# Context loads on ScalarE's queue, six context slots, an unrolled first batch and three maxima through TensorE

## The chip, the cores and the metric

The program runs on one core of a Trainium2 chip. The metric is the device time of one execution in microseconds (us). The engines named are PE (TensorE), DVE (VectorE), ACT (ScalarE), POOL (GpSimd) and SP (SyncE). Each works through its own instructions in order, and semaphores order them against each other.

## The reference

Inputs are x (2, 1024, 2048), a context ctx (2, 2048, 2048), a weight (2048 x 2048), a bias, 64 centroids and an assignment of each output column to a centroid. All is fp32. What is computed:

```python
x = x + matmul(fake_quant(layernorm(x)), fake_quant(ctx))     # each batch: 1024 x 2048 times 2048 x 2048
n = layernorm(x)
dots = softmax(n @ centroids.T / 0.1)
hits = dots > 0.01
dense = n @ weight.T + bias
x = x + where(any(hits, 1)[:, None] & any(hits, 0)[assignments][None, :], dense, 0)
```

## The kernel before

Rows (tokens) are columns of the on-chip result XY: it is held transposed, 16 tiles of 128 features by 2048 tokens. Batch 0 is tokens 0 to 1023.

**Batch 0, attention.** Row tiles of x (128 tokens, 1 MB) come in through `load_x` (L253) into a ring of four tiles. DVE takes their statistics (`stats` L730, `variance` L741), ACT takes the root (`root` L479), DVE inverts it (`inverse_root` L745) and writes the quantized tile as bytes (`to_u8` L763). PE turns it over (`transposes` L1169), and ACT copies the two halves out of PSUM as fp16 (`place_q1T` L484). A context tile T (128 features by 2048, two halves of 512 KB) comes in through `load_ctx` (L262) into one staging buffer RC, and ACT quantizes each half into a slot (`quant_ctx` L495, activation L503). There are four slots in batch 0 and two in batch 1. PE multiplies (`attention` L1198, matmul L1186), and DVE adds the product onto the x that `load_xT` (L271) brought into XY (`add_group` L771, instruction L777).

The first four context tiles are done in quarters, as pairs of row tiles arrive (`quarter` L1190, PEEL = 4): quarter (n, r) is context tile n by row pair r. The other twelve run in steps of two (`step0`), a hardware loop of two steps per pass with one step peeled off at either end, in which the row tiles of batch 1 are quantized as well.

**Queues.** All loads are issued by SP, in program order: x and context loads alternate, and a context load waits for the quantization of the same half of the tile before. While SP waits there, the x loads behind it wait too.

**Between the batches** DVE takes the largest centroid of each partition (L925), POOL reduces it over partitions (`partition_all_reduce` L421), and DVE and ACT split the centroids into two fp16 parts. Only then does DVE read the mean of batch 0 and start to centre it (`centre` L808, instruction L810) beside the attention of batch 1. ACT squares each centred tile (`square` L515, instruction L525), and POOL sums the squares (`add_square` L423, instruction L433). On ACT the squares stand in one order with the context quantizations (`squares0`, `next_ctx`). POOL stores the mean by a DMA of its own before it starts to sum (`save_mean` L390), and the standard deviation after (`save_std` L397, DMA L400).

**Between attention and the dense product** the same happens for batch 1 and for the first two weight tiles: `max_w` (L973, reduction L975), `over_partitions` on POOL (L385, instruction L388), `scale_w` (L969), `high_w` on ACT (L626), `low_w` on DVE (L977). DVE centres batch 1 in between (`centre1` L983). The second of the two all-reduces stands between POOL's sums of squares (j == 4). After the last square DVE joins two partial sums (L1072), PE sums them over partitions (`variance` L1224), and the dense product goes on.

From weight tile 2 on, a loop on all engines works through 14 weight tiles; it uses `over_partitions` too.

Of the kernel before, what the change touches and what calls it, by code (L numbers as in the profile page):

```python
# [39 lines left out]
def bass_xattn_ffn(nc, x, xT, ctx_t, params, w_t, cent_t, bias_t, assign_b, out_t):  # L40
# [15 lines left out]
    with ExitStack() as ctx:  # L56
# [3 lines left out]
        def sem(name):  # L60
# [93 lines left out]
        rdiag = TT[1].rearrange("p (t m) -> p t m", m=P)  # L154
        rs = sb("rs", [P, 5, MT], F32)
# [16 lines left out]
        def spot(t):  # L172
            return t % 3 if t < MT else 2 * (1 - t % 2)

        (x_in0, x_in1, c_in0, c_in1, par_in, xt_in0, xt_in1, misc_in, asg_in, cent_in, w_in0, w_in1, stats_in, stats_saved,
         stored0, stored1) = [sem(n) for n in (
            "x_in0 x_in1 c_in0 c_in1 par_in xt_in0 xt_in1 misc_in asg_in cent_in w_in0 w_in1 stats_in stats_saved "
            "stored0 stored1").split()]
        x_in, c_in, w_in, stored = [x_in0, x_in1], [c_in0, c_in1], [w_in0, w_in1], [stored0, stored1]
# [18 lines left out]
        waited = sem("waited")  # L198
        low_zero, sums_ready, byte_sums, shift_step, mcol_ready, true_ready = [
# [13 lines left out]
        qb_bank = [5, 5, 0, 1]  # L213

# [37 lines left out]
        def _(sp):  # L252
            def load_x(t, s):  # L253

                wait(sp, u8_ready, t - XR + 1)
                apart(sp, t)

                wait(sp, x_in[s], 8 * (t - s))
                apart(sp, t)
                sp.dma_start(xs(t), x[bass.ts(t, P), :].rearrange("p (h m) -> p h m", h=2)).then_inc(x_in[s], 16)  # L260

            def load_ctx(T):  # L262
                for h in range(2):

                    wait(sp, q2_ready, 2 * T - 1 + h)
                    sp.dma_start(ctx_f[h], ctx_all[T, h]).then_inc(c_in[h], 16)

            ctx_all = ctx_t.rearrange("b n h p k m -> (b n) h p k m")
# [9 lines left out]
            for j in range(PEEL):  # L278
                load_x(2 * j, 0)
                load_x(2 * j + 1, 1)  # L280
                if j == 0:
                    load_ctx(0)
                if j < PEEL - 1:
                    load_ctx(j + 1)
                if j == PEEL - 2:
                    load_xT(0, 0, 0)
                    load_xT(0, 1, 1)
            for n in range(2, PEEL):
                load_xT(0, n, n % 2)
            load_x(MT, 0)  # L290
            load_x(MT + 1, 1)
# [6 lines left out]
            def feed0(i, s, rows=True, last=False):  # L298
                load_ctx(2 * i + 2)
                if rows:  # L300
                    load_x(MT + i + 2, s)
                if not last:
                    load_ctx(2 * i + 3)
                if not last:
                    for p in range(2):
                        load_xT(0, 2 * i + 2 + p, p)

            load_x(MT + 2, 0)
            feed0(1, 1)
            with sp.Fori(1, MT // 2 - 1) as j:  # L310
                for s in range(2):
                    feed0(2 * j + s, s)
            feed0(MT - 2, 0, rows=False)
            feed0(MT - 1, 1, rows=False, last=True)
            load_ctx(NT + 1)

            wait(sp, tp_ready, 2 * MT)
            sp.dma_start(TT[0], cent_t.rearrange("p k c -> p (k c)")).then_inc(cent_in, 16)

# [1148 lines left out]
```

## Time and profile before

| | |
|---|---|
| median of 3 runs | 1065.47 us (1063.75 to 1067.26) |
| profiled execution | 1066.8 us, span 1064.8 us |
| mean granted TensorE clock | 0.964 of full speed |
| PE busy | 960.6 us (90%) |
| DVE / ACT / POOL busy | 623.2 / 287.3 / 184.7 us |
| stages by the trace | first quarter 24.7; quarters end 73.4; batch 1 begins 159.5; weight part begins 323.3; dense loop from about 480 |

The time to account for is that in which PE is idle or waits for others: nearly all of it lies in the first 480 us. In the rows below a line begins with its start and its length in us; in brackets stands how long the engine was idle before it, and what ended that.

### The profile page before, as it was taken

The numbers are of one execution on the slowest core, as the hardware profiler recorded it, in microseconds if no ns is written. First come the engines' busy times: TensorE is split into PE (matmuls) and PEld (weight loads), VectorE is DVE, ScalarE is ACT, GpSimd is POOL, SyncE is SP. The second block draws the span as 40 slices with busy tenths as digits, with TensorE's granted clock in tenths as the row PEclk, the third lists the DMA queues.
The fourth block names the chain that finished last, engine by engine and source line by source line (L and its number), as shares of the span: only waits on it lengthen the run. The fifth ranks groups of instructions, "written<-read, shape, count | busy, mean of one in ns | idle before, by whom it ended". The sixth has DMA issues, their size and how long they took to land.

```text
span 1064.8 us, 14128 instructions
## 1 busy us (share of the span) xinstructions
PE 960.6 (90%) x5220; PEld 466.4 (44%) x5220; DVE 623.2 (59%) x928; ACT 287.3 (27%) x289; POOL 184.7 (17%) x106
## 2 busy tenths in 40 slices
PE   1889998698887558979999999999999999999998
PEld 1664443244354225634444444444444444444443
DVE  6976545395996499868854344355254353443433
ACT  3546673455433153422201101101011011011000
POOL 1024331563332276700000000000000000000000
PEclk9999998898998888989999999999999999999999
DMA  8959863564531000102301201111011021010000
GB/s 310 323 198 317 314 219 105 172 203 154 208 108 40 22 18 1 50 40 72 117 30 59 69 20 69 34 55 69 20 69 59 30 69 59 30 59 30 20 30 30
DMA packets 32500, 103.82 MB, mean 98 GB/s; under 512 B 5584, under 2 KB 5584, under 8 KB 30288
## 3 DMA queue, kind: packets, MB, share of 16 engines
q1 hardware_dynamic: 32336, 103.32, 27.6%
q8 instruction: 24, 0.39, 0.2%
q0 software_dynamic: 128, 0.02, 0.1%
q14 instruction: 12, 0.10, 0.1%
HBM read 86.53 MB, written 16.79 MB: 97 GB/s over the span
## 4 chain that ended last, share of the span: by engine, by line
PE 71%; DVE 11%; issue 9%; ACT 4%; POOL 3%; DMA 1%; DVEq 1%; SPq 0%; ACTq 0%; POOLq 0%
PE ps L1355 19%; PE ps L1356 19%; PE ps L1357 19%; PE ps L1186 14%; DVE XY L856 4%; POOL acc L433 3%; DVE RX L851 2%; ACT XY L493 2%; DVE XY L810 1%; DMA RC<-in_ctx_t 1%; DVE XY L777 1%; PE ps L1231 1%; ACT RX L525 1%; ACT RQ L503 1%; DVE RX L820 1%
## 5 line engine op out<-in xcount | busy, mean ns | idle before, releaser
L1355 PE MATMUL ps<-XY,R 128*128 128x512 f16 x1024 | 391.0, 382 | 22.6 <-DVE R L979 20.3
L1356 PE MATMUL ps<-XY,R 128*128 128x512 f16 x1024 | 390.8, 382 | 0.0
L1357 PE MATMUL ps<-XY,R 128*128 128x512 f16 x1024 | 390.4, 381 | 0.0
L1125 DVE TENSOR_TENSOR acc<-acc,RQ 128x512 f32<-128x512 f32 x63 | 43.4, 689 | 248.5 <-ACT acc L674 248.5
L674 ACT ACTIVATE acc<-ps,rsel,osc 128x512 f32<-128x512 f32 x63 | 48.6, 777 | 475.1 <-PE ps L1357 440.8
L1355 PEld LDWEIGHTS ps<-XY,R 128*128 128x128 f16 x1024 | 100.8, 98 | 144.0 <-DVE R L979 13.6
L1357 PEld LDWEIGHTS ps<-XY,R 128*128 128x128 f16 x1024 | 100.8, 98 | 122.6 <-issue 3.2
L1356 PEld LDWEIGHTS ps<-XY,R 128*128 128x128 f16 x1024 | 100.7, 98 | 119.6 <-issue 2.8
L1186 PE MATMUL ps<-R,RQ 128*128 128x512 f16 x512 | 118.4, 393 | 23.0 <-ACT RQ L503 15.1
L388 POOL PARTITION_ALL_REDUCE wst<-wst x16 | 8.5, 534 | 505.0 <-DVE wst L975 469.7
L1186 PEld LDWEIGHTS ps<-R,RQ 128*128 128x128 f16 x512 | 51.0, 101 | 89.9 <-issue 24.7
L1186 PE MATMUL ps<-XY,RQ 128*128 128x512 f16 (+1 forms) x320 | 62.2, 359 | 14.8 <-ACT XY L493 8.8
L777 DVE SCALAR_TENSOR_TENSOR XY<-ps,cst,XY 128x512 f32 (+1 forms) x64 | 46.1, 746 | 49.9 <-PE ps L1186 49.4
L433 POOL TENSOR_TENSOR acc<-acc,RX 128x1024 f32<-128x1024 f32 x24 | 65.8, 2742 | 50.3 <-issue 32.8
L503 ACT ACTIVATE RQ<-RC,par,cst 128x1024 uint8<-128x1024 f32 x48 | 57.6, 1233 | 18.3 <-DMA RC<-in_ctx_t 16.6
L1186 PE MATMUL ps<-XY,RX 128*128 128x512 f16 (+1 forms) x320 | 57.5, 336 | 0.0
L810 DVE TENSOR_TENSOR XY<-XY,RX 128x1024 f32<-128x1024 f32 (+1 forms) x32 | 53.3, 1712 | 0.0
L525 ACT ACTIVATE RX<-XY 128x1024 f32<-128x1024 f32 (+1 forms) x32 | 33.6, 1054 | 67.4 <-POOL acc L433 45.7
L1186 PEld LDWEIGHTS ps<-XY,RQ 128*128 128x128 f16 x320 | 33.3, 106 | 41.2 <-ACT XY L493 9.2
L856 DVE TENSOR_TENSOR XY<-RX,XY 128x1024 f32 (+1 forms) x28 | 49.7, 1774 | 0.2 <-ACT XY L530 0.2
L1128 DVE TENSOR_TENSOR RQ<-RQ,acc 128x512 f32<-128x512 f32 x63 | 43.6, 692 | 6.6
L1112 DVE SCALAR_TENSOR_TENSOR RQ<-RQ,RX 128x512 f32<-128x512 f32 x64 | 44.3, 692 | 2.2
(170 smaller groups left out, 845.6 us busy)
## 6 DMA issues: line engine op xcount, KB each, us to landing
RC<-in_ctx_t SPq DMA_DIRECT2D x64, 512.0 KB, 4.7
XY<-in_x SPq DMA_DIRECT2D x16, 1024.0 KB, 7.5
XY<-in_xT SPq DMA_DIRECT2D x32, 512.0 KB, 6.4
out_t<-RQ SPq DMA_DIRECT2D x64, 256.0 KB, 2.3
RC<-in_w_t SPq DMA_DIRECT2D x8, 1024.0 KB, 5.0
R<-in_w_t SPq DMA_DIRECT2D x8, 1024.0 KB, 5.2
RX<-row_stats SPq DMA_DIRECT2D x1, 2048.0 KB, 8.4
RX<-in_cent_t SPq DMA_DIRECT2D x1, 512.0 KB, 3.9
```

Of the source, the lines that this page charges most:

```text
L433: pool.tensor_tensor(acc0[:, :], acc0[:, :], TT[s], ALU.add).then_inc(accp_ready, 1)
L503: act.activation(q2_low[slot][:, KH * h:KH * (h + 1), :], ctx_f[h], ACT.Identity, scale=col(INV_S2), bias=par[:, 3:4]).then_inc(q2_ready, 1)
L525: act.activation(TT[s], XY[:, j, b * MB:(b + 1) * MB], ACT.Square).then_inc(sq_ready, 1)
L674: act.activation(t_out[g % 2], ps[banks[s][g]][:, :], ACT.Identity, scale=osc[:, s, :], bias=bcol(o)).then_inc(masked_ready, 1)
L777: dve.scalar_tensor_tensor(out=yv, in0=ps[bank][:, :], scalar=col(S12T), in1=yv, op0=ALU.mult, op1=ALU.add).then_inc(y_ready, 1)
L810: dve.tensor_tensor(v, v, MR, ALU.subtract).then_inc(xc_ready, 1)
L856: dve.tensor_tensor(XYh[:, j, (2 * b + 1) * MB:(2 * b + 2) * MB], XN[s], XYh[:, j, 2 * b * MB:(2 * b + 1) * MB], ALU.subtract).then_inc(lo ...
L1112: dve.scalar_tensor_tensor(out=u, in0=u, scalar=1.0 / XN_SCALE, in1=mean_std[:, 1, g * G:(g + 1) * G], op0=ALU.mult, op1=ALU.mult).then_in ...
L1186: last = pe.matmul(acc, qt[:, k, :], q1T(b, k)[:, m], start=(k == 0 and not frac), stop=(k == NK - 1))
L1355: pe.matmul(acc, w_hi[s][:, k, :], hi, start=(k == 0), stop=False)
L1356: pe.matmul(acc, w_hi[s][:, k, :], lo, start=False, stop=False)
L1357: return pe.matmul(acc, w_lo[s][:, k, :], hi, start=False, stop=(k == NK - 1))
```

## The change

Six parts, all outside the dense loop.

1. `load_ctx` moves from SP to ACT. It is called at the end of `quant_ctx`, after both halves, for the next tile; SP keeps x, xT, weights and stores.
2. SP issues the x tiles one after the other, each held back only by its ring place (a semaphore for each of the four places). xT of batch 0 is interleaved with them; the first eight tiles of xT of batch 1 are issued as soon as all rows are quantized.
3. Six context slots in batch 0 in place of four; POOL clears two more.
4. The order of the first pairs changes on ACT (place the rows before the next context tile), on PE (next pair's transposes earlier) and on DVE (one addition later). PE reads its branch flag ahead of the first transposes.
5. The loop over steps of batch 0 is written out on all engines.
6. The maximum over partitions of the centroids and of weight tiles 0 and 1: DVE puts the 128 values on a diagonal, PE multiplies it by a matrix of 1/2048, which gives every partition all 128 values, DVE takes the maximum of them and multiplies by 2048.

```diff
+        slots = [RQ[:, 0:2 * D], RQ[:, 2 * D:4 * D], RX[:, 4 * D:6 * D], RX[:, 6 * D:8 * D], xq[:, :].bitcast(U8), RX[:, 2 * D:4 * D]]
+        peaks = xu8[:, 0:4 * P].bitcast(F32)
+        peak_bank = [7, 2, 2]
...
 @block.sync
-            for j in range(PEEL):
-                load_x(2 * j, 0)
-                load_x(2 * j + 1, 1)
-                if j == 0:
-                    load_ctx(0)
-                if j < PEEL - 1:
-                    load_ctx(j + 1)
...
+            for t in range(2 * PEEL):
+                load_x(t)
+                if t >= PEEL:
+                    load_xT(0, t - PEEL, t % 2)
+            load_x(MT)
+            load_x(MT + 1)
...
+            for t in range(MT + 2, 2 * MT):
+                for p in range(2):
+                    n = 2 * (t - MT) + p
+                    load_xT(0, n, p)
+                load_x(t)
...
+            wait(sp, u8_ready, 2 * MT)
+            for n in range(NT // 2):
+                load_xT(1, n, n % 2)
             wait(sp, attn_ready, NT * GB)
+            for n in range(NT // 2, NT):
+                load_xT(1, n, n % 2)
...
 @block.gpsimd
-            pool.partition_all_reduce(wst[:, 2, 1:2], wst[:, 2, 0:1], P, bass.bass_isa.ReduceOp.max).then_inc(call_ready, 1)
...
-            over_partitions(0, 0)
             save_mean(1)
             for j in pool_tiles:
-                if j == 4:
-                    over_partitions(1, 1)
                 add_square(1, j, j % 2, first=(j == 0))
...
 @block.scalar
+            def load_ctx(T):
+                for h in range(2):
+                    wait(act, q2_ready, 2 * T - 1 + h)
+                    apart(act, T)
+                    act.dma_start(ctx_f[h], ctx_all[T, h]).then_inc(c_in[h], 16)
...
             def quant_ctx(T, slot, free, more=True):
...
+                if more:
+                    load_ctx(T + 1)
...
+            root(0, 0, 2)
             for j in range(PEEL):
-                root(2 * j, 0, 2)
-                if j < PEEL - 1:
-                    quant_ctx(j + 1, j + 1, 0)
                 place_q1T(0, 2 * j, 2 * j, spot(2 * j))
                 place_q1T(0, 2 * j + 1, 2 * j + 1, spot(2 * j + 1))
+                root(2 * j + 2, 0, 2 if j < PEEL - 1 else 1)
+                quant_ctx(j + 1, j + 1, 0)
...
+            for i in range(1, MT):
+                if i < MT - 1:
+                    root(MT + i + 1, 1 - i % 2)
+                refill(2 * i + 4)
+                place_q1T(1, MT + i - 1, i - 1, spot(MT + i - 1))
+                refill(2 * i + 5)
+                byte_sum(MT + i - 1, i - 1, 1 - i % 2)
...
 @block.vector
+            def peak_diagonal(slot):
+                n = (slot + 1) % 3
+                dve.wait_ge(peak_step, 3 * n + 1)
+                dve.tensor_scalar(peaks, ident[:, :], wst[:, slot, 0:1], None, ALU.mult).then_inc(peak_ready, 1)
+            def peak_everywhere(slot):
+                n = (slot + 1) % 3
+                dve.wait_ge(peaks_out, n + 1)
+                dve.tensor_reduce(wst[:, slot, 1:2], ps[peak_bank[n]][:, P:2 * P], AX.X, ALU.max).then_inc(peak_step, 1)
+                dve.wait_ge(peak_step, 3 * n + 2)
+                dve.tensor_scalar(wst[:, slot, 1:2], wst[:, slot, 1:2], float(D), None, ALU.mult).then_inc(peak_step, 1)
...
 @block.tensor
+            def peak_rows(n):
+                pe.wait_ge(peak_ready, n + 1)
+                pe.matmul(ps[peak_bank[n]][:, P:2 * P], onesN[:, :], peaks, start=True, stop=True).then_inc(peaks_out, 1)
...
                 quarter(0, 0, frac)
                 quarter(1, 0, frac)
                 query_sums(0)
+                next_pair(1)
+                quarter(0, 1, frac)
+                quarter(1, 1, frac)
                 quarter(2, 0, frac)
+                next_pair(2)
+                quarter(2, 1, frac)
+                query_sums(1)
                 for n in range(3):
-                    quarter(n, 1, frac)
+                    quarter(n, 2, frac)
                 quarter(3, 0, frac)
                 quarter(3, 1, frac)
+                next_pair(3)
+                quarter(3, 2, frac)
...
-                attention(1, 0, 0, 0, frac, between=lambda: mean(0, 6, 0))
+                attention(1, 0, 0, 0, frac, between=lambda: (peak_rows(0), mean(0, 6, 0)))
...
-            logits0(mid=lambda: mean(1, 3, 0))
+            logits0(mid=lambda: (peak_rows(1), mean(1, 3, 0)))
...
+            dense(0, 0, mid={NK // 2: lambda: peak_rows(2)})
+            dense(0, 1)
```

## Rows read from the trace of the kernel before

**Rows 1.** Page: the chain by engine; the context quantization: busy, mean ns, idle before
```profile
PE 71%; DVE 11%; issue 9%; ACT 4%; POOL 3%; DMA 1%; DVEq 1%; SPq 0%; ACTq 0%; POOLq 0%
...
L503 ACT ACTIVATE RQ<-RC,par,cst 128x1024 uint8<-128x1024 f32 x48 | 57.6, 1233 | 18.3 <-DMA RC<-in_ctx_t 16.6
```
**Rows 2.** Windows: stretch, length, busy us (x instructions) per engine, PEclk, DMA, GB/s
```profile
100.00:125.00 25.00, 25.00 (x129) 11.83 (x128) 15.39 (x37) 16.24 (x18) 7.57 (x4) 1.00 0.91 314
...
450.00:1065.00 615.00, 603.01 (x2807) 272.92 (x2805) 297.63 (x456) 78.59 (x80) 7.79 (x14) 0.99 0.14 51
```
**Rows 3.** Timeline of the quarters: start, length, instruction, idle before
```profile
15.00 1.35 DVE L768 TENSOR_SCALAR xu<-XY,vst 128x2048 uint8<-128x2048 f32 x1
...
19.07 4.11 ACT L493 ACTIVATE XY<-ps,cst 128x1024 f16<-128x1024 uint8 x4
...
24.72 3.57 PE L1186 MATMUL ps<-XY,RQ 128*128 128x256 f16 x16 [6.02 <-issue]
...
29.40 1.35 DVE L768 TENSOR_SCALAR xu<-XY,vst 128x2048 uint8<-128x2048 f32 x1
...
39.37 1.35 DVE L768 TENSOR_SCALAR xu<-XY,vst 128x2048 uint8<-128x2048 f32 x1
...
73.41 1.89 PE L1186 MATMUL ps<-XY,RQ 128*128 128x512 f16 x8
```
**Rows 4.** Context loads issued between 75 and 150 us: issue ns, landing us
```profile
L266 SPq DMA_DIRECT2D RC<-in_ctx_t x23: 327/334/354, 79.0 to 149.4; - x23
...
DMA to landing us min/median/max: 3.4/4.8/5.7
```
**Rows 5.** Timeline of POOL around its all-reduces
```profile
171.97 0.38 POOL L421 PARTITION_ALL_REDUCE wst<-wst  x1 [8.89 <-issue]
...
195.42 4.83 POOL L433 TENSOR_TENSOR acc<-acc,RX 128x1024 f32<-128x1024 f32 x2 [15.76 <-issue]
...
352.00 4.84 POOL L433 TENSOR_TENSOR acc<-acc,RX 128x1024 f32<-128x1024 f32 x2 [10.08 <-issue]
362.89 0.38 POOL L388 PARTITION_ALL_REDUCE wst<-wst  x1 [6.05 <-issue]
370.27 3.97 POOL L433 TENSOR_TENSOR acc<-acc,RX 128x1024 f32<-128x1024 f32 x1 [7.00 <-issue]
...
408.43 1.08 POOL L400 DMA_DIRECT2D row_stats<-rs  x1 [12.35 <-DVE rs L843]
...
410.30 0.27 POOL L465 TENSOR_TENSOR asg_f<-asg_f,asg_n 128x16 f32<-128x16 f32 x1
```
**Rows 6.** Timeline from the end of batch 0 into batch 1
```profile
159.47 3.61 PE L1186 MATMUL ps<-R,RQ 128*128 128x512 f16 x16
...
176.25 2.35 DVE L810 TENSOR_TENSOR XY<-XY,RX 128x1024 f32<-128x1024 f32 x2
...
207.66 0.75 DVE L777 SCALAR_TENSOR_TENSOR XY<-ps,cst,XY 128x512 f32 x1 [12.11 <-PE ps L1186]
...
229.12 4.50 DVE L810 TENSOR_TENSOR XY<-XY,RX 128x1024 f32 x2
...
237.46 4.50 DVE L810 TENSOR_TENSOR XY<-XY,RX 128x1024 f32 x2
```
**Rows 7.** Timeline of DVE and PE through the weight part
```profile
323.32 2.28 DVE L975 TENSOR_REDUCE wst<-RC 128x1 f32<-128x2048 f32 x1
325.66 3.78 PE L1219 MATMUL ps<-RX,onesN 128*128 128x512 f32 x4 [7.06 <-POOL RX L413]
...
337.54 5.46 DVE L810 TENSOR_TENSOR XY<-XY,RX 128x1024 f32<-128x1024 f32 x4
...
363.30 0.15 DVE L913 TENSOR_SCALAR wst<-wst 128x1 f32<-128x1 f32 x1 [15.24 <-POOL wst L388]
...
397.26 1.23 DVE L1072 TENSOR_TENSOR RX<-RX,acc 128x1024 f32<-128x1024 f32 x1
...
406.16 1.66 DVE L840 TENSOR_SCALAR RX<-ident,rs 128x128 f32<-128x128 f16 x8
```

More of the change, by code:

```diff
@@ L198, in bass_xattn_ffn @@
         waited = sem("waited")
+        peak_ready, peaks_out, peak_step = [sem(n) for n in "peak_ready peaks_out peak_step".split()]
         low_zero, sums_ready, byte_sums, shift_step, mcol_ready, true_ready = [
@@ L252, in _, with load_x @@
         def _(sp):
-            def load_x(t, s):
+            def load_x(t):
                 wait(sp, u8_ready, t - XR + 1)
[L256 to L268, printed above, removed]
+                wait(sp, x_in[t % XR], 16 * (t // XR))
+                sp.dma_start(xs(t), x[t * P:(t + 1) * P, :].rearrange("p (h m) -> p h m", h=2)).then_inc(x_in[t % XR], 16)
             xT_v = xT.rearrange("(n p) m -> n p m", p=P)
@@ L377, in _ @@
             pool.memset(zeros16[:, :], 0.0).then_inc(consts, 1)
-            for region in (RQ[:, 0:2 * D], RQ[:, 2 * D:4 * D], RX[:, 4 * D:6 * D], RX[:, 6 * D:8 * D]):
+            for region in slots:
                 pool.memset(region.bitcast(F32), 0.0).then_inc(low_zero, 1)
@@ L620, in _ @@
             highs0(NT // 8, 0)
-            next_ctx(NT - 1, 1)
+            next_ctx(NT - 1, 1, more=False)
             highs0(NT // 8, 1)
@@ L1243, in batch0, with next_pair @@
             def batch0(frac):
+                def next_pair(r):
+                    for s in range(2):
+                        transposes(2 * r + s, s, spot(2 * r + s))
                 quarter(0, 0, frac)
@@ L1269, in batch0 @@
                 query_sums(3)
-                def step0(i, s, last=False):
-                    attention(0, 2 * i, 0, 2 * s, frac)
-                    transposes(MT + i - 1, 1 - s, 2 * s)
-                    attention(0, 2 * i + 1, 1, 2 * s + 1, frac,
-                              between=(lambda: transposes(2 * MT - 1, 1, 0)) if last else None)
-                with pe.Fori(1, MT // 2 - 1) as j:
-                    for s in range(2):
-                        step0(2 * j + s, s)
-                step0(MT - 2, 0)
-                step0(MT - 1, 1, last=True)
+                for i in range(2, MT):
+                    attention(0, 2 * i, 0, 2 * i % len(slots), frac)
+                    transposes(MT + i - 1, (i - 1) % 2, spot(MT + i - 1))
+                    attention(0, 2 * i + 1, 1, (2 * i + 1) % len(slots), frac,
+                              between=(lambda: transposes(2 * MT - 1, 1, spot(2 * MT - 1))) if i == MT - 1 else None)
             def batch1(frac):
                 pe.wait_ge(q1_ready, 4 * MT)
-                attention(1, 0, 0, 0, frac, between=lambda: mean(0, 6, 0))
+                attention(1, 0, 0, 0, frac, between=lambda: (peak_rows(0), mean(0, 6, 0)))
                 attention(1, 1, 1, 1, frac)
@@ L1372, in query_rows @@
                 last.then_inc(qb_ready, 1)
-            logits0(mid=lambda: mean(1, 3, 0))
+            logits0(mid=lambda: (peak_rows(1), mean(1, 3, 0)))
             pe.wait_ge(wlo_ready, 1)
             pe.wait_ge(mu_ready, 2 * GB)
-            for g in range(GB):
-                dense(0, g)
+            dense(0, 0, mid={NK // 2: lambda: peak_rows(2)})
+            dense(0, 1)
             pe.wait_ge(wlo_ready, 2)
```

136 lines of the change are left out of this document (43 added, 93 removed).

## The prediction

> **What bounds the kernel now.** The chain of waits comes first: PE holds 71% of it, DVE 11%, and 9% is "issue", time in which the engine waited for nothing that the profile shows [rows 1]. The windows say where to look: from 450 us on PE is busy for 603.01 of 615 us, and in batch 0's loop for all of 25 [rows 2]. So the dense loop gives nothing, and a gain is one of the 92 us that PE idles or waits before 450 (104 of the span, less 12). The timelines of single engines then show three places. In the quarters the first pair of row tiles is quantized at 15.00, the second only at 29.40, the third at 39.37: the 10.0 between the last two is DVE's own cycle, the 14.4 before is x waiting on SP's queue behind a context load [rows 3]. Between the batches POOL stands idle for 8.89 before its all-reduce and 15.76 before its next sum, and DVE then 12.11 for PE [rows 5, 6]. In the weight part DVE stands 15.24 for an all-reduce, and POOL's own gaps are 10.08, 6.05 and 7.00 [rows 5, 7].
>
> **The quarters (parts 1, 2, 4).** Four x tiles now start at once, beside context 0. At the 314 GB/s of the loop's window [rows 2] 1 MB takes 3.3 us, so the first pair is late by 0 to 3.3; I take 2 (x 1 already came behind x 0), so it is quantized at 17. After that DVE's cycle of 10.0 sets the pace: 27, 37, and 47 plus three additions of 0.75 [rows 6] that stand in the way, 49.2. Context 3 is quantized when DVE has the statistics of that pair (48), two halves of 1.23 [rows 1]: 50.5. Quarters (3,0) and (3,1) follow, 1.8 each (half of the 3.61 of 16 matmuls twice as wide) [rows 6]: 54.1. Then the pair's transposes (about 0.9, an estimate), ACT's placing, 4.11 [rows 3], to 59.2, four quarters of 1.8 and about 1.2 of sums and transposes: 67.6. Before, it was 73.41 [rows 3]: gain 6. Bounds: nothing, if the first pair's delay and ACT's longer order eat it; 10, if there is no delay and the last placing follows the bytes at once. The early flag read is inside this: PE started 1.5 after the last placing (19.07 + 4.11 against 24.72) [rows 3].
>
> Here the Trainium skill speaks against the change. "DMA: Bandwidth & Descriptors", section "Issuing engines are not separate DMA queues", says that loads issued by several engines run on the same DMA engines and interleave, and that a second issuer saves only issue time. No row of before has a second issuer. By that rule alone this stage would gain 8 issues of 0.33 us or 2.7 us, as an estimate, and the kernel would take 1033; I keep 6, because what goes is a wait in SP's order and no bandwidth.
>
> **Batch 0's loop (parts 1, 3, 5).** PE needs a context tile each 7.17 us ((159.47 - 73.41) / 12) [rows 3, 6]. ACT's supply now runs in a ring: two halves 2.47 [rows 1], its own semaphore and the first issue about 0.5 (0.33 shown on SP, 1.08 for POOL's issue) [rows 4, 5], then the landing L, and again: s = L + 3.0. Before, the next first half was issued while the second was quantized; this 1.2 is what the move costs. L was 3.4 to 5.7, median 4.8 [rows 4], with x and xT ahead in the same queue. Now most of xT is issued during the quarters, so I take L = 4.1 and s = 7.1. Tile 4 is quantized at about 62, tile 15 at 62 + 11s, and PE wants that at 67.5 + 11 x 7.17 = 146.4; the loss is 11s - 84.4 where positive: 0 for L up to 4.6, 1.4 at 4.8, 11 at 5.7. ACT has the time: 16.24 of 25 busy [rows 2] is 9.3 in a step of 14.3, and four issues add 1.3 (4.3 by POOL's). What waits behind an ACT waiting for a landing is the placing of batch 1's rows, and behind that PE's transposes; six slots cover one such wait each step. On SP the context waits go; xT and x are held by ring places alone, and the first half of batch 1's xT, wanted 20 us later, by the last bytes. The written-out loop costs nothing while PE is full (25.00 of 25) [rows 2]; the two more clears are for tiles that are quantized 45 us later. Term: 0, between -11 and 0.
>
> **Between the batches (part 6).** Let E be batch 0's end (159.47 before). New chain: last addition and the reduction over the centroids to E + 2.1 (1024 elements, half of 2.28) [rows 7]; the diagonal 0.2 (1.66 / 8) [rows 7]; PE is in its first group until E + 3.6, and the matmul of 128 fp32 columns takes at most 0.5 (a quarter of 3.78 / 2) [rows 7]; six short DVE instructions at 0.2, to E + 5.4; the split on ACT and DVE and, beside it on PE, the mean (3.78 and its columns), to E + 8; mean column and start of centring E + 8.8. Before, E + 16.8 [rows 6]: 8.0 gained. DVE gains two instructions a maximum, PE 0.5; both are inside the chain.
>
> Next, POOL's 15.76 [rows 5]. Its sum needs no return from an all-reduce now, so ACT's squares and the context tiles between them no longer stand. Tile 7's centring began at 237.46 = E + 78. New: E + 8.8 and seven tiles; at DVE's shared pace of 8.34 (229.12 to 237.46) [rows 6] this is E + 67, at PE's 7.17 E + 59. PE sets it for the first three tiles and DVE after: E + 62, so 16 in all, between 11 and 19. The second half of batch 1 goes at DVE's pace; ACT's issues lie in its idle time there.
>
> **The weight part (part 6).** Let X be the end of the first reduction, 325.6. Centring began at X + 11.9 [rows 7]. New: diagonal, matmul, DVE's short instructions X + 2.2 (PE stands at this place anyway, 7.06 for POOL's sum) [rows 7], then the two splits, each about as long as the reduction: X + 6.9. 5.0 gained. Second maximum: DVE comes to it after four centrings (5.46), a copy, a reduction (2.28) and two centrings (2.35 to 4.50) [rows 6, 7], X + 18 to 20. PE does its matmul after 27 of the first dense group's, at 0.215 each (603.01 / 2807) [rows 2], so at X + 17.7 at the latest if the clock is full (the group began by X + 11.9 before), or 23.6 at half. I take no wait and the scale at X + 20; it was X + 38. 18 gained so far. Two more of POOL's sums now lie beside DVE's centrings, where a pair takes 4.50 instead of 2.35: 4 lost. The last join (397.26) comes 14 earlier, between 8 (all centrings slow) and 20. From it to the end nothing changes.
>
> **Sum.** 6 + 0 + 16 + 14 = 36 of the profiled execution's 1066.8 (span 1064.8 and 2.0 around it): 1030.8. It lies 0.12% above the median of 1065.47, so 1030 by the median.
>
> **Rivals.**
> *Supply from ACT.* With L = 5.7, the largest in the loop, batch 0 loses 11: 1041. The same mechanism is the way to slower: at L = 7.9 (s = 10.9) its loss is 36, and all is given back; at 9, 1077. For it: x tiles and context share the bandwidth, and the ring holds only two halves. Against: the median of 4.8 was had in a busier queue [rows 4].
> *POOL's gaps belong to its DMA issue.* Both long gaps follow `save_mean`'s DMA; less the plain return of 7.00 they leave 8.8 and 3.1 [rows 5]. If these stay, about 10 of the gain goes: 1040. Against: after the DMA at 408.43 a POOL addition ran at 410.30 [rows 5].
> *DVE and POOL slow each other.* POOL's earlier sums fall wholly onto DVE's work: 11 in place of 16, 8 in place of 14: 1041.
> *x comes no earlier, or PE comes late to the maxima.* Each gives back 6: 1036, inside the forecast's own range; both and the supply's 11, 1053.
>
> **How the numbers follow.** Forecast 0.55, 1030 with 1021 to 1037 of its own. Supply mildly short 0.12, POOL's DMA 0.08, contention 0.15 (1040 or so each), several together 0.05 (1053), supply at 7.9 or above 0.05 (slower). All terms at their better bounds give 1018; the range is 1018 to 1052. Within 0.3% (3 us, about what a measurement tells) is a narrow strip: faster 0.92, same 0.03, slower 0.05.
>
> **What would show it.** Right: bytes of pair 1 near 27, quarters over by 68, no context wait of PE in the loop, batch 1 from 153; no POOL gap over 2 us before its sums; centring 9 after E and 7 after X; DVE's wait at the second scale under 3; the dense loop as long as before. Wrong: PE waiting for ACT's quantization between 70 and 150, landings over 5, a gap before POOL's first sum without an all-reduce, or DVE waiting for PE's maximum.

## The result and the profile after

The changed kernel takes 1053.41 us (median of 4 runs, 1049.03 to 1055.35) against 1064.94 for the kernel before: a ratio of 0.9883 (95% interval 0.9848 to 0.9919). The forecast was 1030, its range 1018 to 1052. The profiled execution took 1049.03 us, with a span of 1047.2, 17.6 less than before; it is the fastest of the four, and by the medians the gain is 11.5. Line numbers from here on are those of the kernel that a fence names.

First the page: the shares of the chain, then the two queues.

```profile
PE 69%; DVE 16%; issue 5%; DMA 5%; ACT 3%; DVEq 1%; POOL 1%; ACTq 0%; SPq 0%; POOLq 0%
...
q1 hardware_dynamic: 23120, 69.76, 18.9%
q10 hardware_dynamic: 9216, 33.56, 9.5%
...
RC<-in_ctx_t ACTq DMA_DIRECT2D x64, 512.0 KB, 4.6
```

Beside [rows 1], "issue" fell from 9% to 5%, but DMA rose from 1% to 5% and DVE from 11% to 16%. Next the quarters, which answer to [rows 3]: DVE's and PE's timelines (start, length, instruction, idle before).

```profile
14.51 3.62 DVE L705 TENSOR_SCALAR vst<-mv 128x2 f32<-128x2 f32 x1
...
19.92 1.35 DVE L730 TENSOR_SCALAR xu<-XY,vst 128x2048 uint8<-128x2048 f32 x1
...
29.90 1.35 DVE L730 TENSOR_SCALAR xu<-XY,vst 128x2048 uint8<-128x2048 f32 x1
...
40.57 0.17 DVE L712 RECIPROCAL vst<-vst 128x2 f32<-128x2 f32 x1 [2.49 <-ACT vst L440]
...
41.97 1.35 DVE L730 TENSOR_SCALAR xu<-XY,vst 128x2048 uint8<-128x2048 f32 x1
...
55.69 1.35 DVE L730 TENSOR_SCALAR xu<-XY,vst 128x2048 uint8<-128x2048 f32 x1
```
```profile
29.08 1.22 PE L1171 MATMUL ps<-XY,RQ 128*128 128x256 f16 x5 [5.46 <-issue]
...
74.00 7.07 PE L1171 MATMUL ps<-XY,xq 128*128 128x512 f16 x32
...
81.57 7.07 PE L1171 MATMUL ps<-XY,RX 128*128 128x512 f16 x32
99.30 8.36 PE L1171 MATMUL ps<-XY,RQ 128*128 128x512 f16 x32 [10.67 <-DVE XY L739]
...
172.99 2.97 PE L1171 MATMUL ps<-R,RQ 128*128 128x512 f16 x13 [0.19 <-issue]
```

The quarters end at 74.00, as before (73.41), and batch 1 begins at 172.99 in place of 159.47. In between stands one wait of 10.67 us, which ACT's and DVE's timelines explain:

```profile
82.91 2.62 ACT L470 ACTIVATE RQ<-RC,par,cst 128x1024 uint8<-128x1024 f32 x2 [4.72 <-DMA RC<-in_ctx_t]
...
91.89 1.24 ACT L470 ACTIVATE RQ<-RC,par,cst 128x1024 uint8<-128x1024 f32 x1 [3.84 <-DMA RC<-in_ctx_t]
93.36 1.24 ACT L470 ACTIVATE RQ<-RC,par,cst 128x1024 uint8<-128x1024 f32 x1 [0.23 <-DMA RC<-in_ctx_t]
...
95.01 1.91 ACT L481 ACTIVATE cu<-xu 128x2048 uint8<-128x2048 uint8 x1 [0.41 <-ACT RQ L470]
```
```profile
97.15 1.35 DVE L730 TENSOR_SCALAR xu<-XY,vst 128x2048 uint8<-128x2048 f32 x1 [10.00 <-ACT cu L481]
98.41 2.72 DVE L739 SCALAR_TENSOR_TENSOR XY<-ps,cst,XY 128x512 f32<-128x512 f32 x4
```

Read them as a chain: context tile 7 lands late, ACT's byte sum (the sum of a row tile's quantized bytes, L481) stands behind it in ACT's order, DVE's next `to_u8` waits for the byte sum (it writes over the bytes being summed), four additions stand behind `to_u8` on DVE, and PE waits for the first of them, because its accumulators come free there. PE doesn't wait for the context tile that it is about to use: that is tile 6, quantized at 85.5 (82.91 + 2.62), while PE is busy with tile 5 until 88.6. The landings of the context loads (min/median/max) in the stretches 62 to 80 and 125 to 165, beside [rows 4]:

```profile
DMA to landing us min/median/max: 6.6/6.7/8.1
...
DMA to landing us min/median/max: 3.5/4.3/4.9
```

Last the two stages in which the maxima were moved, beside [rows 5 to 7]: POOL and DVE.

```profile
183.03 1.20 POOL L357 DMA_DIRECT2D row_stats<-true_mean  x1 [6.75 <-DVE true_mean L759]
185.01 1.03 POOL L388 COPY acc<-RX 128x1024 f32<-128x1024 f32 x1 [0.78 <-ACT RX L494]
186.20 2.35 POOL L394 TENSOR_TENSOR acc<-acc,RX 128x1024 f32<-128x1024 f32 x1 [0.16 <-ACT RX L494]
```
```profile
172.83 0.75 DVE L739 SCALAR_TENSOR_TENSOR XY<-ps,cst,XY 128x512 f32<-128x512 f32 x1 [3.15 <-PE ps L1171]
...
182.64 2.35 DVE L772 TENSOR_TENSOR XY<-XY,RX 128x1024 f32<-128x1024 f32 x2
...
346.53 0.28 DVE L878 TENSOR_REDUCE wst<-ps 128x1 f32<-128x128 f32 x1
...
379.92 1.23 DVE L1057 TENSOR_TENSOR RX<-RX,acc 128x1024 f32<-128x1024 f32 x1
```

POOL's gaps of 15.76, 10.08 and 7.00 are gone, centring begins 9.7 after the end of batch 0, DVE doesn't wait at the second scale (346.53), and the join stands 53.3 behind the first weight tile's maximum (71.7 before).

### The profile page after: what moved, and what is told of

It is laid out like the page before. It is cut to its first block, busy times and chain, and to the rows that moved or that the text cites. A ratio compares the mean times of both kernels' runs of the same rounds, so it can differ in the third digit from the quotient of the medians.

```text
span 1047.2 us, 13794 instructions
## 1 busy us (share of the span) xinstructions
PE 956.5 (91%) x5226; PEld 465.9 (44%) x5226; DVE 635.8 (61%) x937; ACT 289.1 (28%) x289; POOL 185.6 (18%) x105
## 4 chain that ended last, share of the span: by engine, by line
PE 69%; DVE 16%; issue 5%; DMA 5%; ACT 3%; DVEq 1%; POOL 1%; ACTq 0%; SPq 0%; POOLq 0%
PE ps L1339 19%; PE ps L1340 19%; PE ps L1341 19%; PE ps L1171 11%; DVE XY L818 4%; DMA RC<-in_ctx_t 4%; DVE XY L772 3%; DVE RX L813 2%; ACT XY L451 1%; DVE XY L739 1%; DVE RX L782 1%; DMA XY<-in_x 1%; ACT RQ L470 1%; PE ps L1221 1%; DVE R L964 1%
## 5 line engine op out<-in xcount | busy, mean ns | idle before, releaser
L1339 PEld LDWEIGHTS ps<-XY,R 128*128 128x128 f16 x1024 | 100.6, 98 | 129.6 <-issue 11.3
L1171 PE MATMUL ps<-R,RQ 128*128 128x512 f16 x512 | 116.1, 387 | 13.2 <-DVE XY L739 7.9
L1171 PEld LDWEIGHTS ps<-R,RQ 128*128 128x128 f16 x512 | 50.2, 100 | 78.6 <-DVE XY L739 13.2
L394 POOL TENSOR_TENSOR acc<-acc,RX 128x1024 f32<-128x1024 f32 x24 | 69.4, 2893 | 34.2 <-ACT RX L494 31.7
L1171 PE MATMUL ps<-XY,RQ 128*128 128x256 f16 (+1 forms) x256 | 48.1, 353 | 22.2 <-DVE XY L739 10.7
L739 DVE SCALAR_TENSOR_TENSOR XY<-ps,cst,XY 128x512 f32<-128x512 f32 (+1 forms) x64 | 45.5, 744 | 27.2 <-PE ps L1171 27.2
L470 ACT ACTIVATE RQ<-RC,par,cst 128x1024 uint8<-128x1024 f32 x44 | 52.9, 1234 | 28.5 <-DMA RC<-in_ctx_t 23.2
L772 DVE TENSOR_TENSOR XY<-XY,RX 128x1024 f32<-128x1024 f32 (+1 forms) x32 | 56.7, 1815 | 0.0
L1113 DVE TENSOR_TENSOR RQ<-RQ,acc 128x512 f32<-128x512 f32 x63 | 43.6, 692 | 6.6
L376 POOL TENSOR_TENSOR acc<-acc,XY 128x1024 f32<-128x1024 f32 x15 | 35.3, 2356 | 67.9 <-DVE XY L739 66.8
L1100 DVE TENSOR_TENSOR RQ<-RQ,RX 128x512 f32<-128x512 f32 x64 | 44.3, 692 | 2.2
```

The costliest lines, as they stand in the source:

```text
L394: pool.tensor_tensor(acc0[:, :], acc0[:, :], TT[s], ALU.add).then_inc(accp_ready, 1)
L470: act.activation(q2_low[slot][:, KH * h:KH * (h + 1), :], ctx_f[h], ACT.Identity, scale=col(INV_S2), bias=par[:, 3:4]).then_inc(q2_ready, 1)
L739: dve.scalar_tensor_tensor(out=yv, in0=ps[bank][:, :], scalar=col(S12T), in1=yv, op0=ALU.mult, op1=ALU.add).then_inc(y_ready, 1)
L772: dve.tensor_tensor(v, v, MR, ALU.subtract).then_inc(xc_ready, 1)
L1100: dve.tensor_tensor(u, u, mean_std[:, 0, g * G:(g + 1) * G], ALU.add).then_inc(y_step, 1)
L1171: last = pe.matmul(acc, qt[:, k, :], q1T(b, k)[:, m], start=(k == 0 and not frac), stop=(k == NK - 1))
```

## The experiments

All were compared with the kernel before on the same chip, whose median there lay between 1064.56 and 1068.90 us, so compare the ratios rather than the times. The stage times are those of each profile: the end of the quarters, the end of context tile 7's quantization on ACT, the mean step (two tiles) from tile 7 to tile 15 on ACT, and the start of batch 1, all in us.

| run | time | ratio (95%) | quarters | tile 7 | step | batch 1 |
|---|---|---|---|---|---|---|
| before | 1064.94 | 1 | 73.4 | 92.2 | 13.3 | 159.5 |
| after | 1053.41 | 0.988 (0.985–0.992) | 74.0 | 94.6 | 13.2 | 173.0 |
| e1 | 1034.23 | 0.969 (0.967–0.971) | 76.8 | 96.3 | 13.0 | 163.0 |
| e4 | 1080.01 | 1.013 (1.011–1.015) | 73.4 | 93.2 | 13.0 | 172.0 |
| e2 | 1049.75 | 0.983 (0.981–0.986) | 74.0 | 94.7 | 14.0 | 170.7 |
| e3 | 1049.01 | 0.984 (0.981–0.987) | 74.0 | 94.3 | 12.4 | 172.1 |
| e5 | 1051.56 | 0.987 (0.983–0.990) | 74.7 | 90.3 | 15.5 | 172.5 |
| e6 | 1052.54 | 0.987 (0.983–0.991) | 74.3 | 91.5 | 15.8 | 174.2 |
| e10 | 1053.21 | 0.985 (0.982–0.987) | 74.1 | 91.4 | 15.9 | 174.7 |
| e13 | 1050.40 | 0.988 (0.982–0.994) | 73.6 | 90.3 | 16.1 | 174.4 |
| e17 | 1050.77 | 0.982 (0.980–0.984) | 73.2 | 89.5 | 15.0 | 169.0 |
| e7 | 1048.10 | 0.983 (0.980–0.987) | 72.8 | 92.5 | 13.0 | 171.3 |
| e8 | 1049.08 | 0.982 (0.978–0.987) | 71.7 | 93.4 | 13.1 | 172.3 |
| e9 | 1048.99 | 0.983 (0.981–0.984) | 70.4 | 89.7 | 13.5 | 168.4 |
| e11 | 1054.94 | 0.987 (0.982–0.992) | 73.7 | 90.9 | 16.5 | 176.3 |
| e15 | 1051.35 | 0.986 (0.980–0.992) | 74.6 | 92.3 | 16.5 | 178.2 |
| e12 | 1085.68 | 1.017 (1.012–1.022) | 72.6 | 92.9 | 20.4 | 205.4 |
| e14 | 1037.23 | 0.975 (0.970–0.980) | 73.9 | 85.2 | 13.4 | 160.0 |
| e18 | 1038.60 | 0.974 (0.970–0.978) | 73.5 | 86.4 | 14.4 | 163.4 |
| e16 | 1035.92 | 0.968 (0.966–0.971) | 71.0 | 82.8 | 13.6 | 157.3 |

These are single profiles, and they differ by a few us where the code doesn't: e1's quarters are those of before and end 3.4 later. The granted clock was 0.5 there from 36.8 to 43.6, where it was 1.0 before, and the 32 matmuls from 38.06 took 6.38 us in place of 3.67. The twelve kernels with the startup of the change end the quarters between 72.6 and 74.7.

PE's own step is 14.35: in e14 it never waits between 73.92 and 160.02, and (160.02 − 73.92) / 6 = 14.35.

**Which part gives the gain: e1 and e4.** e1 puts part 6 alone into the kernel before; e4 takes part 6 alone out of the changed kernel.

```diff
 # e1: kernel before, with peak_diagonal, peak_rows, peak_everywhere for slots 2, 0, 1
-            over_partitions(0, 0)
-                if j == 4:
-                    over_partitions(1, 1)
 # e4: kernel after, with the three partition_all_reduce of before
```

> The kernel before with part 6 alone (three maxima through TensorE, none on GpSimd before the dense loop); loads, slots and order of batch 0 as before. Theory (the stages add up): the maxima gained 12.6 us between the batches and 18.4 in the weight part, and parts 1 to 5 lost 13.5 before batch 1; so this kernel ends batch 0 at 159.5 as before and takes about 1035 us (ratio 0.971). Rival (the maxima's gain is half a filling of time that the later batch 0 had opened): batch 1 and the weight part gain less from an earlier start, 1045 or more.

> The changed kernel with part 6 undone: the three maxima on GpSimd as before, parts 1 to 5 kept. Theory (the stages add up): batch 0 ends near 173 as in the changed kernel, and the 31 us of the maxima are lost: 1080 to 1084 (ratio 1.015). Rival (part 6 itself makes batch 0 late): batch 0 ends at 165 or earlier and the time is 1070 or less.

Both times came out as expected. The maxima alone give 33 us, more than the whole change; without them the rest costs 13. The stages of e1 did not: batch 1 begins at 163.0 and not at 159.5, by the later quarters, and from there to the end it takes 870.3 us (before 905.4, after 874.2), so part 6 alone gains 35 behind batch 0 and not 31.

**One wait of the loop at a time: e2, e3, e5, e6.** e2 puts the byte sum ahead of the second refill. e3 issues a half's load right behind that half's quantization. e5 lets xT follow the context in place of running ahead. e6 is e5 with e2.

```diff
 # e2
-                refill(2 * i + 5)
                 byte_sum(MT + i - 1, i - 1, 1 - i % 2)
+                refill(2 * i + 5)
 # e3, in the loop over halves of quant_ctx
+                    if more: load_half(T + 1, h)
 # e5, SP
+                load_x(t)
+                wait(sp, q2_ready, 2 * n)
                 for p in range(2): load_xT(0, n + p, p)
-                load_x(t)
```

> The changed kernel, with ScalarE's byte sum of a row tile moved ahead of the second context tile of the step (as it stood before the change). Theory A (order on ScalarE): DVE's 10.0 us for the byte sum and PE's 10.7 for DVE go; tiles 6 to 11 were there within 1 us of when PE would have wanted them, so batch 0 ends 9 to 11 earlier, near 163, and the time is about 1043 (ratio 0.980). Rival B (bandwidth: loads land in 7 to 8 us while x and xT run ahead on SP): PE then waits for the context tiles themselves, batch 0 ends 3 earlier at most, 1050.

> The changed kernel, with the load of each half of the next context tile issued right after the quantization of that half, in place of both after the second. Theory A (what the move costs is the 1.2 us by which each first half is issued later): each tile comes 1.2 us earlier, tiles 5, 6 and 7 together 3 to 4, PE's 10.7 us wait shrinks to 6 or 7; about 1049 (ratio 0.985). Rival B (bandwidth): the landing gets longer by as much as the issue comes earlier, no change, 1053.

> The changed kernel, with SP's loop of batch 0 turned round: each x tile first, and the two xT tiles of a step only when the context tile before them is quantized (semaphore q2_ready). Theory B (the context loads landed late between 60 and 100 us because x and xT of several steps ran ahead on the other queue and shared the DMA engines): landings there fall from 6.7 to about 4.5, PE's 10.7 us wait goes or falls under 3, batch 1 begins near 163, the time is about 1043 (ratio 0.979). Rival A (ScalarE's order alone: both halves issued late, byte sum behind the wait): landings matter little, gain under 3, 1050 or more.

> As e5, with the byte sum also ahead of the second context tile of a step. Theory B: the wait had one cause, so this gains no more than 2 us over e5; PE waits for neither DVE nor context in the loop, batch 1 begins at 74 + 86 = 160 to 162, about 1041. Rival A: the order is the larger part, and this is 5 or more better than e5.

None brought more than 2.3 us in the start of batch 1, and e2 loses that again behind it (879.9 us from there to the end, after 874.2). In e2 the wait goes from tile 6 to tile 8: PE stands 5.25 before 111.00, as the byte sum of the next step stands behind an even tile that lands late. The releaser named there, ACT's quantization, is not it: tile 8, which PE needs, had been ready since 104.28, and DVE's first addition behind the byte sum ends at 110.84 (110.10 + 0.74). From ACT's, DVE's and PE's timelines of e2:

```profile
101.42 1.24 ACT L470 ACTIVATE RX<-RC,par,cst 128x1024 uint8<-128x1024 f32 x1 [6.12 <-DMA RC<-in_ctx_t]
...
108.84 1.35 DVE L730 TENSOR_SCALAR RX<-XY,vst 128x2048 uint8<-128x2048 f32 x1 [10.86 <-ACT cu L481]
...
111.00 9.30 PE L1171 MATMUL ps<-XY,RX 128*128 128x512 f16 x32 [5.25 <-ACT RX L470]
```

In e5 and e6 the median landing from 75 to 150 falls to 4.8, but the longest stay at 8.4. Tile 7 comes 3 to 4 us earlier, and now the mean step of ACT is 15.5 to 15.8, more than PE's 14.35. Holding xT back alone doesn't give the loop back.

**All of them, and the burst split: e10, e13, e17.** e10 is e2, e3 and e5. The other two build on it: e13 issues x one tile ahead of the xT pair, e17 issues both only when the context half before them has landed.

```diff
 # e13, SP                              # e17: c_in[1] in place of q2_ready
+                wait(sp, q2_ready, 2 * n - 2)      # wait(sp, c_in[1], 16 * n)
                 load_x(t)
                 wait(sp, q2_ready, 2 * n)          # wait(sp, c_in[1], 16 * (n + 1))
                 for p in range(2): load_xT(0, n + p, p)
```

> e3, e5 and e2 together: each half's load issued after its own half, xT paced, byte sum ahead of the second refill. Theory C (the ring): with a landing of 4.6 a half takes 1.24 + 0.8 + 4.6 = 6.6 us, under PE's 7.17 per half step, so PE waits no more between 75 and 160; batch 1 begins at 160 to 163, time 1038 to 1043. Rival B (what sets the landing is how much is in flight; an earlier issue only lands later, as in e3): landings 6 to 8, PE still waits, batch 1 at 171 to 173, time 1049 to 1052.

> e10 with the burst split: in the loop SP issues x (1 MB) when the even context tile of a step is quantized and the xT pair (1 MB) when the odd one is, so that each tile of context has 1 MB beside it and none 2 MB. Theory F (in e10 one half in four lands in 6.5 to 8.4 us because x and the xT pair run beside it, and ACT's order makes this one half the period of a step: landing + 2.5 of two halves + 4.1 of placing and byte sum + issue = 15.1 to 17.0, over PE's 14.3): landings of 4 to 5.5, step period 14.3 to 14.6, batch 1 begins at 161 to 165, time 1038 to 1044. Rival B (the volume in flight, not its order): landings evened out at 5.5 to 6.5, batch 1 at 170 to 173, time 1048 to 1053.

> e13 with x and the xT pair issued on SP only when the second half of the context tile before them has landed, in place of at the same moment as its load: two queues and ACT's issuing as in e13, but no context half shares the engines with the start of a burst. Theory F1 (the second half's landing of 7.0 us beside a burst on the other queue makes the step 15.9): that landing falls to 4 to 5, the step to 13 to 14.3, batch 1 begins at 160 to 164, time 1037 to 1042. Rival F2 (what a load costs ACT itself, 0.34 us of issue and 0.4 of waiting for its own activation, four times a step, makes the step too long): step 15 to 16, batch 1 at 169 to 172, time 1047 to 1052.

e10 and e13 came out near their rival B, the volume in flight: batch 1 at 174.7 and 174.4, and landings (min/median/max, 75 to 150) of 3.3/6.1/8.5 and 3.5/5.7/8.2, so the shorter landings that theories C and F started from did not come. e17 shortened the step to 15.0, still over 14.35, with the time and the start of batch 1 that its rival F2 said; but its landings did not fall to the 4 to 5 of F1 either, so it doesn't decide between the two by itself.

**Who issues: e12, e14, e18.** In all three SP issues the context loads 6 to 17 again. e14 has one queue in the order of before. e18 has two: POOL issues the loop's x and xT. e12 was meant to be e14 and loads each x one step too late.

```diff
 # e14, SP, in place of the loop over t
+            load_x(MT + 2)
+            for i in range(1, MT - 1):
+                feed_ctx(2 * i + 4)
+                if i < MT - 2: load_x(MT + i + 2)     # e12: load_x(MT + i + 1)
+                feed_ctx(2 * i + 5)
+                for p in range(2): load_xT(0, 2 * i + 2 + p, p)
 # quant_ctx, and the byte sum as in e2
-                if more:
+                if more and not (isinstance(T, int) and PEEL + 1 <= T <= NT):
 # e18: SP has feed_ctx alone; POOL, ahead of add_sum(0, n): x for even n, two xT for odd n
```

> In the loop alone, context tiles 6 to 17 are issued by SP again, in the old alternation with x and xT on one queue, each half after its own half's quantization, and the byte sum stands where it was before the change; six slots, maxima and startup as after. Theory: it is the second queue running ahead, not the slots or the unrolled loop, that costs the 13 us of the loop; then landings return to 4.8, PE's waits for DVE and ACT go, batch 1 begins at 160 to 163 and the time is 1038 to 1043. Rival (slots, order or the written-out loop cost it): batch 1 at 171 to 173, 1049 to 1052.

> e12 with the x tiles one step earlier, as they were before the change (in e12 each x tile was loaded in the step that needs its statistics: ACT waited 10.4 to 10.9 us for DVE's variance in every step). One queue, context and x or xT in turn, six slots. Theory F (order on the queue decides): landings 4 to 5, batch 1 begins at 160 to 163, time 1037 to 1042. Rival (six slots or the written-out loop cost the loop's 13 us): batch 1 at 170 to 173, time 1048 to 1053.

> e14 with the loop's x (from tile 12) and xT (from tile 6) issued by POOL, each ahead of POOL's sum of the context tile before it, at about the times of e14; SP issues context alone, so there are two queues as in the change and in e13, but a load costs ACT nothing. Theory F1 (what the second queue has in flight beside a half is what makes the step too long): landings 5.5 to 7, steps of 15 to 16, batch 1 at 168 to 172, time 1046 to 1051. Theory F2 (a load issued by ACT costs it 0.4 to 0.8 us of waiting for its own activation and stands in order with placing, byte sum and roots; beside that the landing of 5.7 would do): step 13 to 14.3, batch 1 at 160 to 163, time 1036 to 1040.

e12 tells only what a late x costs: ACT's root waits 10.4 to 11.3 us in each step. e14 gives the loop back (86.1 us, before 86.06) with six slots and the loop written out, so neither of these costs anything. e18 keeps two queues and takes the loads off ACT: 1038.6, a little outside the step and the start of batch 1 that its F2 named (14.4 and 163.4), and far from its F1. Its loop takes 89.9 us, 3.8 over PE's own. The landings of e17 and e14 from 75 to 150, in this order, are nearly alike while the steps are 15.0 and 13.4, so landings don't seem to be the whole difference:

```profile
DMA to landing us min/median/max: 3.2/5.5/6.7
...
DMA to landing us min/median/max: 3.5/5.2/6.6
```

The waits view (engine, line, what it waited for: total us, times, longest) from 74 to 160 shows the chain in e13 and its absence in e14:

```profile
DVE xu L736 <- ACT cu L487: 16.4, 3, 7.6
DVE RX L736 <- ACT cu L487: 15.0, 2, 7.9
ACT RX L476 <- DMA RC<-in_ctx_t: 14.2, 5, 4.2
ACT RQ L476 <- DMA RC<-in_ctx_t: 12.9, 6, 4.9
...
PE ps L1177 <- DVE XY L745: 7.4, 4, 2.3
```
```profile
DVE bnst L707 <- DMA XY<-in_x: 15.3, 5, 5.2
DVE XY L749 <- PE ps L1181: 11.9, 7, 2.7
ACT RQ L480 <- DMA RC<-in_ctx_t: 10.1, 7, 3.5
ACT RX L480 <- DMA RC<-in_ctx_t: 9.5, 5, 3.4
```

In e13 DVE waits 31.4 us for ACT's byte sums; in e14 it waits for PE and for x. What an issue costs ACT itself stands in ACT's timeline of e13, and next to it one odd tile of e14:

```profile
87.38 1.24 ACT L476 ACTIVATE RQ<-RC,par,cst 128x1024 uint8<-128x1024 f32 x1
88.65 0.34 ACTq L461 DMA_DIRECT2D RC<-in_ctx_t  x1
89.03 1.24 ACT L476 ACTIVATE RQ<-RC,par,cst 128x1024 uint8<-128x1024 f32 x1 [0.41 <-ACT RQ L476]
90.31 0.36 ACTq L461 DMA_DIRECT2D RC<-in_ctx_t  x1
90.71 0.20 ACT L442 ACTIVATE vst<-vst 128x1 f32<-128x1 f32 x1 [0.44 <-ACT RQ L476]
```
```profile
82.81 2.37 ACT L480 ACTIVATE RQ<-RC,par,cst 128x1024 uint8<-128x1024 f32 x2
85.08 0.20 ACT L450 ACTIVATE vst<-vst 128x1 f32<-128x1 f32 x1
```

Without an issue, activations follow each other without a gap. With one, ACT lets its activation end, issues, and stands idle 0.41 to 0.44: four times a step 1.7 us, on an engine whose step of 14 to 16 is mostly work and landing waits in one order. By the waits view from 74 to 160 ACT stands 22.6 us for landings and never behind an issue of its own in e14, 29.0 and 0.4 in e18, 27.8 and 4.9 in e17, 33.1 and 5.8 in e13.

**The startup: e7, e8, e9, and with the loop e11, e15, e16.** e7 moves two clears of POOL behind the first statistics, e8 holds x 2 and later until POOL's constants are done, e9 is both with PE's first transposes inside the branch of batch 0. e11 is e9 on e10, e15 on e13, e16 on e14.

```diff
 # e7, POOL                                # e8, SP, in load_x's loop
-            for region in slots:           +                if t == 2: sp.wait_ge(consts, 5)
+            for region in slots[:PEEL]:
...
+            pool.wait_ge(var_ready, 6)
+            for region in slots[PEEL:]: ...
 # e9, PE: the two transposes(t, t, spot(t)) stand in batch0
```

> The changed kernel, with the clears of the two additional slots put off until DVE has the variances of the first six tiles. Theory (DVE's first variance took 3.62 us, until GpSimd's clears ended, where it took 0.78 before, with four): it ends 1.8 us earlier, the first bytes at 18.1 in place of 19.9, and the quarters end 1.8 earlier, 72. Rival (that instruction waits for something else): no change at 19.9. For the whole 1 to 2 us either way, as the context supply sets the loop.

> The changed kernel, with SP's third and later x loads held until GpSimd's constants are ready. Theory (GpSimd's first instruction that needs loaded code began at 12.0 in place of 8.9 because the code came beside four x tiles and the context): it begins at 9 to 10, the first context tile is quantized 2 to 3 us earlier, and DVE's first variance is free of the clears 2 to 3 earlier; the third and fourth x tile land by 20, in time for DVE. First bytes near 17, quarters over near 71. Rival: it begins at 12 as before, and nothing moves.

> The two late clears of e7, the held x tiles of e8, and the first transposes inside the branch of batch 0, so that PE's 5.5 us of idle time without a releaser lie beside its wait for the bytes. Theory A (the startup's three delays add up): first bytes 17 to 18, PE's first quarter from 25 to 26 (29.08), quarters over at 69 to 71 (74.00). Theory C (the loop is paced by the ring of one staged context tile on ACT, so what comes early in the quarters waits in the loop): batch 1 still begins at 170 to 172, time 1047 to 1050. Rival D (the loop's loss is fixed and the quarters' gain is kept): batch 1 at 168 to 169, time 1044 to 1046.

> e9 and e10 together. Theory C: quarters over at 70, batch 1 at 157 to 159, time 1034 to 1038. Rival B: batch 1 at 169 to 172, time 1046 to 1050.

> e13 with the startup of e9 (clears late, x held, first transposes inside the branch). Theory F: quarters over at 70 to 72, batch 1 at 158 to 162, time 1034 to 1040, where e1 (the maxima alone) was 1034. Rival B: 1046 to 1051.

> e14 (one queue in the loop, old alternation) with the startup of e9 (clears late, x held, first transposes inside the branch), which brought PE's first quarter from 29.08 to 24.58 and the end of the quarters from 74.00 to 70.38 without any gain in the time, since the loop of e9 was paced by its loads. Theory F: now the gain of the quarters stays: quarters over at 70 to 71, batch 1 at 156 to 157.5 (160.02 in e14), time 1033 to 1035, ratio about 0.972 (e14 0.975, the maxima alone 0.969). Rival (the loop of e14 has no slack left either): batch 1 at 159 to 160, ratio 0.975.

e9 ends the quarters 3.6 earlier than the change and has PE's first quarter at 24.58, the idle 5.46 gone into the wait for the bytes. Its ratio (0.983) is that of e7 and e8, and not the sum of their gains; e7's quarters (72.8) lie within those of the unmended startup, and e8's (71.7) 0.9 below. In e11 and e15 the end of the quarters didn't move. In e11 PE begins 0.5 later than in e9 and waits 0.6 longer for context 1, and two groups of its matmuls run longer: 3.57 us against 2.53, and 6.38 against 5.33, the latter at a mean granted clock of 0.55 against 0.68. In e15 the clears ended late again (17.32, e9 15.94) and PE began at 26.53. In e16 the gain is kept up to batch 1 (157.28, e14 160.02) and lost behind it: in the profiles, from there to the end e16 takes 877.8 us and e14 873.6. PE waits 5.21 at 187.20 for a context tile (3.32 in e14), since ACT stands 8.75 for its landing while SP issues the early xT loads of batch 1.

```profile
184.33 1.24 ACT L485 ACTIVATE RQ<-RC,par,cst 128x1024 uint8<-128x1024 f32 x1 [8.75 <-DMA RC<-in_ctx_t]
```

All kernels with these early xT loads and with the maxima on TensorE take 872.3 to 880.4 us from the start of batch 1 to the end, e1 870.3. That the early loads cost these few us fits the landing in e16, but no run moves them alone.

e16 and e1 are the fastest and can't be told from each other (0.966 to 0.971 and 0.967 to 0.971). The five other parts, mended as far as these runs go, bring nothing that can be measured beside the maxima.

## Why the prediction was wrong

| term | predicted | measured in the trace | how |
|---|---|---|---|
| quarters | +6 | −0.6 | 74.00 against 73.41 |
| loop of batch 0 | 0 | −12.9 | 99.0 against 86.06 |
| between the batches | +16 | +12.6 | tile 7's centring at E + 65.4, before E + 78 |
| weight part | +14 | +18.4 | join at X + 53.3, before X + 71.7 |
| sum | 36 | 17.5 | span 1064.8 − 1047.2 = 17.6 |

**The maxima were right.** Centring after X came at 6.9 as said, after E (172.99) at 9.7 (8.8 said). "No wait at the second scale" held, and POOL's gaps went with the all-reduces, which leaves nothing for the rival that a DMA issue causes them. The two sizes were off by 3.4 and 4.4 in opposite directions. Of the 16, the prediction's own paces (8.8 + 3 × 7.17 + 4 × 8.34) give tile 7 at E + 63.7 and not E + 62, so 14.3. Of the 14, the second scale came at X + 19.9 (20 said); the 4 us taken off for POOL's sums beside DVE's centrings did not show, as scale to join took 33.4 us (34.0 before).

**"Cost 0" for the loop was the step that failed.** The prediction took the landing of before for the one of after, 4.1 to 5.7 [rows 4], from a queue in which x and xT stood behind context. Three things were not in it. First, with context gone from its queue SP had nothing that held xT back: it issued four x tiles and four xT pairs, 8 MB, between 57 and 84; context landed in 6.6 to 8.1, and tile 7 came at 94.6, where e14 has it at 85.2. Second, the way from a late tile to PE goes over the byte sum, `to_u8` and the additions; the prediction looked only at placing and transposes behind a refill. Third, the issue takes ACT's own time; the prediction had counted 1.3 us of it a step, as taken from idle time, and not as a part of the one chain that ACT's step is. Its formula of a steady shortage was wrong in kind: over tiles 4 to 15 ACT takes 7.20 a tile (68.05 to 147.25), about the 7.1 it said, but 8.85 from 4 to 7, beside the burst. Its sign of a short supply, PE waiting for ACT's quantization, did not appear; a landing over 5 did. The loss is one wait of 10.67, a tile partly at half clock behind it (8.36 for 7.07; granted 0.5 from 91.7 to 101.9), and about 1 more.

**Two losses, one behind the other.** That fits that no single remedy helped. Left alone, SP runs ahead and makes one long wait. Paced, context tiles come sooner, but then x and xT lie beside the loads in every step, and with the issue on ACT its step is 15.0 to 16.1 (e11 and e15, with the other startup, 16.5). With the loads on SP the step is 13.4 on one queue and 14.4 on two. What isn't settled is how the 15 to 16 splits. e18 stands about as long for landings as e17 and is 0.6 a step shorter without the gaps, which speaks for ACT's own issues as one part; but e18 also moves x and xT to POOL's queue, whose sharing with the other may differ, and the run with ACT's gaps and one queue was not made.

The Trainium skill, "DMA: Bandwidth & Descriptors", section "Issuing engines are not separate DMA queues", says that loads of different engines run on the same 16 DMA engines and interleave. The trace agrees: the landing of the same 512 KB load is 6.7 beside SP's bursts and 4.3 when these are over. In e18 the loop on two queues loses 3.8 us and not 12.9.

**The quarters' +6** failed at its first number: the first bytes were to come at 17 and came at 19.92. x 0 landed at 9.0 (6.9 before), the 2 that was taken, and DVE's variance took 3.62 (0.78 before), ending when POOL's six clears did. The prediction had taken the two more clears as free, since their tiles are quantized 45 us later; with them out of the way (e7) the first bytes come at 18.90. PE then started 2.5 behind the last placing (1.5 before), after a 5.46 us gap without a releaser. In that gap the line's view shows a compare-and-branch on PE's queue, 6.31 us long from 22.6 (5.97 before), which the early flag read didn't shorten and e9's move hid behind the wait for the bytes:

```profile
L1287 PEldq COMPARE_BRANCH  x2: 3731/5020/6308, 22.6 to 169.1; - x2
```

DVE's cycle was not 10 throughout but 9.98, 12.07 and 13.72: the third pair waited 2.49 for its root, which stands behind a placing on ACT, and the fourth 1.54 for PE's products ahead of additions. The best of the mended startups reaches 70.4; no run reached 67.6. Of the −0.6 itself nothing follows, as single profiles differ by more.

The rival "supply from ACT" (1041, slower than before from a landing of 7.9) had the cause, late landings, without the way by which they reached PE. Its chances, 0.12 and 0.05, were low, because the landing behind them came from a queue that the change did away with. "Several together, 1053", at 0.05, has the measured time by other parts; that is luck. And the range was narrower than its own terms: their worse bounds, 0 − 11 + 11 + 8, add up to 8, or 1059.

## What to carry to other kernels

A load order on one queue is also a brake: taking one kind of load off it lets the others run ahead, so the landing times of the old trace don't hold for the new one. Before moving an issue to a busy engine, write out that engine's step as one chain (work, landing waits, gaps of its own issues) and follow what stands behind its last item on the other engines; compare the sum with the step of the engine that should set the pace. When single remedies move the wait but not the time, undo the part as a whole.

## What the chip showed that was not expected

DVE's first variance ends when POOL's clears do, though it waits for nothing of theirs: within 0.04 us of the last clear in all twenty kernels, at 13.21, 18.13, 16.96 and 16.85 in the kernels before, after, e7 and e8, where the last clear ends at 13.18, 18.10, 16.92 and 16.82. Its length follows (0.78, 3.62, 2.27 and 2.42 us; 0.17 for the next pair). DVE's and POOL's timelines of e7:

```profile
14.69 2.27 DVE L708 TENSOR_SCALAR vst<-mv 128x2 f32<-128x2 f32 x1
```
```profile
12.62 0.28 POOL L336 TENSOR_SCALAR_AFFINE_SELECT ident<-ident 128x128 f16<-128x128 f16 x1 [11.69 <-issue]
...
15.09 1.83 POOL L343 MEMSET RX<- 128x1024 f32 x2
```

The first row of POOL is the other surprise: POOL's first instruction after its first clear came after a gap of 7.93 us before, 11.08 after, 11.69 in e7, and 9.79 in e8, which holds back all x tiles but two. More x in flight doesn't account for it: with x held it was also 10.69 (e9), 10.61 (e11), 12.07 (e15) and 11.18 (e16), and without it was 10.10 to 11.69 in e7 and the twelve kernels with the startup of the change. The startup of before gave 7.74 again in e1. Which part of the change makes it longer stays open.
